# Softmax sums on four column groups with the inverse spread through DRAM, and a first layer whose second pass goes by token halves

**Trace summary.** How to read it: one execution, slowest core, us unless ns; L and a number is a source line. 1 busy time by engine, 2 the same in 40 slices (tenths; PEclk the granted TensorE clock), 3 DMA queues, 4 the chain that set the end, 5 groups by cost and what they waited for, 6 DMA issues and landing times.

```text
span 3130.3 us, 44135 instructions; the slowest of 8 cores (3124.9 to 3130.3 us)
## 1 busy us (share of the span) xinstructions
PE 2987.5 (95%) x13295; PEld 1286.3 (41%) x13564; DVE 2481.5 (79%) x2285; ACT 2282.5 (73%) x2383; POOL 121.8 (4%) x234
## 2 busy tenths in 40 slices
PE   7899999999999999999999999999999999999994
PEld 2334444444444444444444444444444334444441
DVE  3689999999999999999999999999999980000005
ACT  4578888888888888888888888888888881111110
POOL 0100000001000100010000000000000000000000
PEclk9899999999999999999999999999999999999997
DMA  8621032114110401141113112311320157533327
GB/s 243 112 34 18 18 52 37 18 18 62 27 19 18 71 18 18 25 65 23 20 31 58 19 25 39 50 18 18 49 40 11 32 141 177 136 68 68 70 52 275
DMA packets 61197, 179.15 MB, mean 57 GB/s; under 512 B 7976, under 2 KB 16296, under 8 KB 56360
## 3 DMA queue, kind: packets, MB, share of 16 engines
q0 software_dynamic: 33120, 104.99, 21.0%
q1 hardware_dynamic: 27848, 71.32, 7.0%
HBM read 251.11 MB, written 21.76 MB: 87 GB/s over the span
## 4 chain that ended last, share of the span: by engine, by line
PE 89%; ACT 4%; issue 3%; DVE 2%; DMA 1%; DVEq 0%; ACTq 0%; POOL 0%; SPq 0%; POOLq 0%
PE PC L432 17%; PE PB L415 15%; PE PA L415 13%; PE PX L402 13%; PE PX L432 8%; PE PB L471 7%; PE PA L471 7%; PE PX L444 2%; PE PX L441 2%; ACT PT L592 2%; DVE ACC L740 1%; ACT QC L592 1%; ACT RL L570 1%; ACT RL L566 1%; PE PX L286 1%
## 5 line engine op out<-in xcount | busy, mean ns | idle before, releaser
L740 DVE TENSOR_TENSOR ACC<-ACC,PT 128x1024 f32<-128x1024 f32 x1242 | 1451.0, 1216 | 46.9 <-ACT PT L592 36.2
L592 ACT ACTIVATE PT<-PA 128x1024 bf16<-128x1024 f32 x714 | 732.9, 1026 | 98.3 <-PE PA L415 61.8
L592 ACT ACTIVATE PT<-PB 128x1024 bf16<-128x1024 f32 x714 | 732.5, 1026 | 91.8 <-PE PB L415 58.6
L402 PE MATMUL PX<-XB,WQ 128*128 128x512 bf16 x1944 | 656.9, 379 | 17.6 <-ACT RL L566 15.4
L740 DVE TENSOR_TENSOR ACC<-ACC,QC 128x1024 f32<-128x1024 f32 x543 | 643.6, 1216 | 18.7 <-ACT QC L592 14.3
L415 PE MATMUL PB<-QC,KT 128*128 128x512 bf16 x2009 | 600.1, 378 | 28.1 <-ACT PT L592 13.9
L415 PE MATMUL PA<-QC,KT 128*128 128x512 bf16 x2005 | 599.3, 379 | 14.0 <-ACT PT L592 7.4
L432 PE MATMUL PC<-PT,VT 128*128 128x512 bf16 x1855 | 554.4, 379 | 2.0
L592 ACT ACTIVATE QC<-PA 128x1024 bf16<-128x1024 f32 x310 | 318.3, 1027 | 42.8 <-PE PA L415 32.1
L592 ACT ACTIVATE QC<-PB 128x1024 bf16<-128x1024 f32 x310 | 318.1, 1026 | 41.6 <-PE PB L415 29.7
L415 PEld LDWEIGHTS PB<-QC,KT 128*128 128x128 bf16 x2048 | 185.1, 97 | 315.2 <-issue 127.8
(11 more groups left out here) (208 smaller groups left out, 1580.3 us busy)
## 6 DMA issues: line engine op xcount, KB each, us to landing
WQ<-wq POOLq DMA_DIRECT2D x64, 512.0 KB, 5.4
XB<-wo POOLq DMA_DIRECT2D x32, 1024.0 KB, 8.4
KT<-kt POOLq DMA_DIRECT2D x64, 256.0 KB, 4.0
VT<-vt POOLq DMA_DIRECT2D x64, 256.0 KB, 3.9
QC<-x SPq DMA_DIRECT2D x20, 512.0 KB, 19.3
XB<-x SPq DMA_DIRECT2D x19, 512.0 KB, 8.1
QQ<-QQ SPq DMA_DIRECT2D x128, 64.0 KB, 2.2
y<-XB SPq DMA_DIRECT2D x10, 512.0 KB, 9.7
```

The lines of the kernel that those rows point to most:

```text
L402: mm = t.matmul(PQ, wq(h, j), half(xb(j), tt), start=(j == 0), stop=(j == DT - 1))
L592: sc.activation(pslot(s), SC[s % 2][:, :], AF.Exp, bias=-SHIFT, scale=ISQ).then_inc(aP, 1)
L740: v.tensor_tensor(acc(tt), acc(tt), pslot(s), ALU.add).then_inc(vAcc, 1)
```

**Old kernel.**

| | before |
|---|---|
| time, median of 3 runs | 3175.86 us |
| lowest and highest of them | 3131.47 and 3457.95 us |
| the profiled execution's own time | 3131.81 us |
| its span (slowest core; all 8: 3124.9 to 3130.3 us) | 3130.3 us |
| TensorE busy | 2987.5 us (95%) |
| VectorE busy | 2481.5 us (79%) |
| ScalarE busy | 2282.5 us (73%) |
| TensorE's share of the chain that ended last | 89% |

**Computes.**

```python
def ffn(x):                      # 8 experts of rank 16
    scores = 8 * softmax(x @ Wr.T + br)
    low = einsum('bsd,hrd->bshr', x, A)
    return 2 * einsum('bshr,hor,bsh->bso', low, B, scores)

def attn(x):                     # 32 heads of 128, 8 KV heads, 8192 keys
    q = rope((x @ Wq).reshape(heads))
    p = softmax(q @ K.T / sqrt(128))
    return (p @ V) @ Wo

x = x + 0.5 * ffn(layernorm(x))
x = x + attn(layernorm(x))
x = x + 0.5 * ffn(layernorm(x))
```

**Change tried.** Attention's sums: the 512 tokens of a unit are taken as four quarters of 128. Each quarter has its own matmuls, with 32 columns of ones, that write 32 PSUM partitions of their own (0, 32, 64, 96). The result is 128x128 in place of 128x512, with each row repeated 32 times. ScalarE takes logarithm and exponential of this smaller tile; SyncE writes one row of each quarter to DRAM and reads it back broadcast over 128 partitions, and the context is scaled 11 steps after a unit's end instead of 5. Step 29 of the first 56 units moves from VectorE's sum to TensorE's, and steps 29 and 30 are summed together.

The head: the column sums of the weights A are taken inside the first pass (from its tile 22 on) by 512 columns at a time; A comes in four pieces; B comes later, and its sum is taken by ScalarE. The second pass goes over the first half of the tokens for all 32 tiles and then over the second half, with four PSUM buffers of 512 columns, and the first query product of half 0 runs inside the second half's loop.

```diff
-NDVE = 30
+NDVE = 29
...
-    return n >= NDVE or (U == NU - 1 and n > NST // 2 and n % 2 == 1)
+    return n > NDVE or (n == NDVE and U < ULATE) or (
+        U == NU - 1 and n > NST // 2 and n % 2 == 1)
+
+
+
+
+ULATE = NU - 8
...
+    il_d = nc.dram_tensor("ilb", [2, 512], F32).ap()
...
+        def pe_weight_sums(t):
+            for c in range(8):
+                for k in range(2):
+                    t.matmul(PA[32 * k:32 * k + 1, 0:CH], ONES[:, 0:1],
+                             ATW[:, c * CH:(c + 1) * CH], start=(c == 0), stop=(c == 7))
+            t.matmul(PB[:, 0:DT * 10], ONES[:, :], WR1[:, :], start=True, stop=True).then_inc(tWS, 1)
+
         def pe_first_pass(t):
             t.wait_ge(vConst, 1)
-            t.wait_ge(dAT, 16)
             t.wait_ge(dWR, 16)
-            for j in range(DT):
-                for k in range(2):
-                    t.matmul(PA[32 * k:32 * k + 1, 0:128], ONES[:, 0:1], at(j),
-                             start=(j == 0), stop=(j == DT - 1))
-                mm = t.matmul(PA[:, 512:520], ONES[:, :], WR1[:, j * 10 + 1:j * 10 + 9],
-                              start=(j == 0), stop=(j == DT - 1))
-            mm.then_inc(tWS, 1)
             for p, i in enumerate(ORD1):
+                if p == 0 or i % 8 == 0:
+                    t.wait_ge(dAT[i // 8], 16)
+                if p == 22:
+                    pe_weight_sums(t)
                 t.wait_ge(vCast, p + 1)
                 pe_low(t, xb(i), i, p == 0)
...
+                t.wait_ge(vCh, 1)
+                t.matmul(half(PA, 0), ONESF[0:1, :], LGS[0:1, 0:CH], start=True, stop=False)
...
         def pe_second_pass(t):
             t.wait_ge(vLP, 1)
+            t.wait_ge(vBS, 1)
             for k in range(2):
-                t.matmul(half(PA, k), BSN[:, :], half(LP, k), start=True, stop=False)
-                mm = t.matmul(half(PA, k), NROW[:, :], LGS[0:1, k * CH:(k + 1) * CH],
-                              start=False, stop=True)
+                mm = t.matmul(half(PA, k), BSN[:, :], half(LP, k), start=False, stop=True)
             mm.then_inc(tM2, 1)
             t.wait_ge(aNM, 1)
-            for i in range(DT + 2):
-                if i < DT:
-                    if i == 1:
+
+            for u in range(2 * DT + 4):
+                if u < 2 * DT:
+                    hf, i = u // DT, u % DT
+                    if u == 2:
                         t.wait_ge(aG, 1)
-                    if i >= 3:
-                        t.wait_ge(vXB, i - 2)
-                    for k in range(2):
-                        t.matmul(half(OB[i % 3], k), bt(i), half(LP, k), start=True, stop=False)
-                        mm = t.matmul(half(OB[i % 3], k), ONES[:, :], half(NM, k),
-                                      start=False, stop=True)
-                    mm.then_inc(tO, 1)
-                if i >= 2:
-                    t.wait_ge(aSq2, i - 1)
-                    for k in range(2):
-                        mm = t.matmul(half(PX, k), ONES[:, :], half(SQ2[i % 2], k),
-                                      start=(i == 2), stop=(i == DT + 1))
-                    mm.then_inc(tVar, 1)
-
-        def pe_first_q(t):
-            t.wait_ge(vXB, DT)
-            for tt in range(2):
-                for j in range(DT):
-                    if tt == 0 and j % 16 == 0:
-                        t.wait_ge(dWQ[j // 16], 16)
-                    mm = t.matmul(half(PC, tt), wq(0, j), half(xb(j), tt),
-                                  start=(j == 0), stop=(j == DT - 1))
-                    if j in (15, 31):
-                        mm.then_inc(tQ, 1)
+                    if u >= 4:
+                        t.wait_ge(vXB, u - 3)
+                    t.matmul(OBH[u % 4], bt(i), half(LP, hf), start=True, stop=False)
+                    t.matmul(OBH[u % 4], ONES[:, :], half(NM, hf),
+                             start=False, stop=True).then_inc(tO, 1)
+                    if hf == 1 and 12 <= i < 28:
+                        pe_first_q(t, 0, 2 * i - 24, 2 * i - 22)
+                if u >= 4:
+                    w = u - 4
+                    t.wait_ge(aSq2, w + 1)
+                    t.matmul(half(PX, w // DT), ONES[:, :], SQ2H[w % 4], start=(w % DT == 0),
+                             stop=(w % DT == DT - 1)).then_inc(tVar, 1)
+
+        def pe_first_q(t, tt, j0, j1):
+            for j in range(j0, j1):
+                if tt == 0 and j % 16 == 0:
+                    t.wait_ge(dWQ[j // 16], 16)
+                if tt == 1:
+                    t.wait_ge(vXB, DT + j + 1)
+                mm = t.matmul(half(PC, tt), wq(0, j), half(xb(j), tt),
+                              start=(j == 0), stop=(j == DT - 1))
+                if j in (15, 31):
+                    mm.then_inc(tQ, 1)
...
-            if n == FIRST_PE[U]:
+
+            run = [m for m in (n - 1, n) if n == NDVE + 1 or m == n]
+            run = [m for m in run if on_pe(U, m) and (n > NDVE or U == NU - 1)]
+            if U == NU - 1 and n == NDVE + 1:
+                run = [n]
+            if run and run[0] == FIRST_PE[U]:
                 t.wait_ge(aQe, min(U + 4, NU))
                 if U > 0:
                     t.wait_ge(aLn, U)
+            for m in run:
+                for k in range(2):
+                    for g in range(4):
+                        t.matmul(PQ[32 * g:32 * g + 32, 0:128], ONES[:, 0:32],
+                                 quarter(half(pslot(IDX[U, m]), k), g),
+                                 start=(m == FIRST_PE[U] and k == 0), stop=False)
             if n == NST - 1:
                 t.wait_ge(vFold, U + 1)
-                t.matmul(PQ, ONESF[:, :], RL[:, :], start=False, stop=False)
-            if on_pe(U, n):
-                for k in range(2):
-                    mm = t.matmul(PQ, ONES[:, :], half(pslot(s), k),
-                                  start=(n == FIRST_PE[U] and k == 0), stop=(n == NST - 1 and k == 1))
-                if n == NST - 1:
-                    mm.then_inc(tL, 1)
+                for g in range(4):
+                    mm = t.matmul(PQ[32 * g:32 * g + 32, 0:128], ONESF[:, 0:32],
+                                  quarter(RL, g), start=False, stop=True)
+                mm.then_inc(tL, 1)
...
+            if F == 0:
+                sc.wait_ge(dBT, 16)
+                sc.activation(BT[:, :], BT[:, :], AF.Copy, accum_out=BSUM[:, :]).then_inc(aBS, 1)
...
         def ac_second_pass(sc):
             sc.wait_ge(tM2, 1)
-            sc.activation(NM, PA[:, :], AF.Copy).then_inc(aNM, 1)
-            for i in range(DT):
-                sc.wait_ge(vXB, i + 1)
-                if i >= 2:
-                    sc.wait_ge(tVar, i - 1)
-                sc.activation(SQ2[i % 2], xb(i), AF.Square).then_inc(aSq2, 1)
-            sc.wait_ge(tVar, DT)
-            sc.activation(TMP[:, :], PX[:, :], AF.Ln, bias=CST[:, 1:2],
+            sc.activation(NM, PA[:, :], AF.Copy, scale=-1.0 / (128 * D)).then_inc(aNM, 1)
+            for u in range(2 * DT):
+                sc.wait_ge(vXB, u + 1)
+                if u >= 4:
+                    sc.wait_ge(tVar, u - 3)
+                sc.activation(SQ2H[u % 4], half(xb(u % DT), u // DT), AF.Square).then_inc(aSq2, 1)
+                if u == DT + 16:
+                    ac_rstd(sc, 0)
+                if u == DT + 30:
+                    ac_q_evict(sc, 0)
+            ac_rstd(sc, 1)
+
+        def ac_rstd(sc, k):
+
+            sc.wait_ge(tVar, (k + 1) * DT)
+            sc.wait_ge(vXB, DT + 13)
+            sc.activation(RST[k], half(PX, k), AF.Ln, bias=CST[:, 1:2],
                           scale=1.0 / D).then_inc(aLv, 1)
-            sc.wait_ge(aLv, 1)
-            sc.activation(TMP[:, :], TMP[:, :], AF.Exp, scale=-0.5).then_inc(aRst, 1)
+            sc.wait_ge(aLv, k + 1)
+            sc.activation(RST[k], RST[k], AF.Exp, scale=-0.5).then_inc(aRst, 1)
 
         def ac_ln_sum(sc, U):
             sc.wait_ge(tL, U + 1)
-            sc.activation(RL[:, :], PQ, AF.Ln).then_inc(aLn, 1)
+            if U >= 2:
+                sc.wait_ge(dLW, 16 * (U - 1))
+            sc.activation(LR[:, :], PQ[:, 0:128], AF.Ln).then_inc(aLn, 1)
 
         def ac_inv_sum(sc, U):
             sc.wait_ge(aLn, U + 1)
-            sc.activation(RL[:, :], RL[:, :], AF.Exp, scale=-1.0).then_inc(aRL, 1)
...
         def dv_second_pass(v):
-            for i in range(DT):
-                v.wait_ge(tO, i + 1)
+            for u in range(2 * DT):
+                hf, i = u // DT, u % DT
+                v.wait_ge(tO, u + 1)
                 if i >= NXF:
-                    v.wait_ge(dX[i], 32)
-                v.tensor_tensor(xb(i), OB[i % 3][:, :], xslot1(i), ALU.add).then_inc(vXB, 1)
+                    v.wait_ge(dX[i], 32 + 16 * hf)
+                v.tensor_tensor(half(xb(i), hf), OBH[u % 4], xhalf(i, hf), ALU.add).then_inc(vXB, 1)
+            dv_rstd(v, 0)
+            dv_rope(v, 0)
+
+        def dv_rstd(v, k):
             v.wait_ge(dRC, 32)
-            v.wait_ge(aRst, 1)
```

(164 more changed lines are left out.)

**Outcome.** Run time went down by 2.3%.

The changed kernel takes 3059 us where the kernel before takes 3131 us: ratio 0.9771, 95% interval 0.9755 to 0.9787, so 72 us faster. The median of all its executions is 3259.51 us, because in two of the four the cores of one die ran at a lower granted clock (0.82 to 0.86 in place of 0.99), and such executions are left out of every comparison here. The profiled execution took 3059.18 us.

What follows compares the result with a forecast made beforehand. The prediction took TensorE and VectorE together to bound attention, and VectorE's adds to bound the head's second pass. Terms of 32 + 10 + 24 = 66 us from 3131 gave 3065 us, range 3015 to 3120.

Steps and rivals of the forecast that it cites:

- Attention was put at 42 us: In attention: 32 us from cheaper sums on TensorE over 64 units, plus some 10 us from the smaller logarithm.
- the head was put at 24 us: In the head: 14 us moved under the second pass, 4 us row broadcasts, 7 us earlier first pass, less 1 us.
- The shorter logarithm: In attention: a logarithm of a quarter of the size shortens the query product's wait for it, worth some 10 us.
- That a change pays in attention only if it relieves both engines: In attention: TensorE (2049 of 2100 us busy) and VectorE (2031) bound together, and this change relieves both.
- The estimate of 1.2 us for the new sums of a unit: In attention: TensorE's sums fall from 1.72 to about 1.2 us a unit, 0.5 us less in 64 units, 32 us.
- The output stage: Evidence that column groups run side by side: four matmuls of 512 columns take 0.32 us, in series 0.86.
- the inverse's way through DRAM waits for nobody: In attention: the inverse's DRAM way has six more steps before its use and waits for nobody; no cost counted.
- The shorter chain up to the second pass: In the head: float row broadcasts leave, 4 us; earlier first pass, perhaps 7 us; B's sum on ScalarE gives back 1 us.
- the 14 us for moving half of the query product and the rope's wait under the second pass: In the head: half the query product and the rope wait move under a second pass bound by VectorE's adds, 14 us.
- The way to the slower side: In attention: short matmuls in series take 3.2 us a unit, 96 us more, about 3200 us; slower by over 2%: 0.07.

**Why the prediction was right, and where its terms were wrong.**

The forecast was 3065 us, and 3059 us was measured. That the total came so close is luck: two errors stood against each other. Attention was put at 42 us and gave 68, and the head was put at 24 us and gave about 4.

**The main cause** is that the closing sums of a unit became cheap on TensorE, because their matmuls go to four column groups, each of which writes 32 PSUM partitions of its own. With four groups, 24 matmuls of 128 columns with bfloat16 inputs, counting both runs, and the float ones take 0.79 us of the chain; with the same matmuls all on one group they take 2.42 us, and the kernel 3181 us in place of 3059. With the changed head and the old sums the kernel took 3127 us, with the new sums 3086 us: 41 us. The shorter logarithm is in these 41 us; the query product's wait for it fell by 9 us between the two (14.4 to 5.3 us from 400 to 2500 us).

**That a change pays in attention only if it relieves both engines** was right for one half of the change and wrong for the other. The new sums relieve TensorE alone, and by themselves they gave 41 us. The relief of VectorE is the second part of the gain, and it does need the first. Moving the add of tile 29 from VectorE to TensorE costs 17 us with the old sums (3144 against 3127 us) and gains 27 us with the new ones (3059 against 3086 us). With the new sums and without the move VectorE was busy 493 of 500 us, where it had been 484 with the old sums: it became the next limit.

**The estimate of 1.2 us for the new sums of a unit** was a little high. Measured are 1.01 us with the gap at each of the two runs, so the saving against the 1.72 us before is 0.71 us and not 0.5, or 45 us in the 63 distances between 64 units and not 32. The distances shrank by 63 us together; these 45 us and 10 us of the logarithm leave 8 us that are not put down to one cause. The output stage, where four matmuls of 512 columns on four groups took 0.32 us and four in series would take an estimated 0.86, was the right evidence: the factor there is 2.7, and between one and four groups in attention it is 2.42/0.79 = 3.1. The Trainium skill, "TensorE: Matmul & The Clock Gate", Part 3 (Packing small matmuls), reports 2.38 times for three column tiles; these traces show a factor of the same kind, 3.1 on four groups, and none with three.

**The shorter logarithm** was put at 10 us. The wait of the query product for it fell from 15.4 to 5.7 us, and with all short matmuls on one group and 512 columns in the logarithm again it was back at 13.8 us. So this term held.

**That the inverse's way through DRAM waits for nobody** was wrong. It is so in 62 of 64 units, but near the end of attention its 2 KB write was issued behind 13 loads of 512 KB, took 16 us and stopped TensorE for 11.4 us, and behind the last unit it cost TensorE 1.5 us. With the write of the first of the two and its read issued ahead of the loads the kernel took 3050.5 us, 9 us less by the ratios. I had looked at the steps between a unit's end and its use, not at what else the same issuing engine has in flight.

**The head was put at 24 us and gave about 4 us** when run with the old attention. The shorter chain up to the second pass was sized about right: the pass began 8.2 us earlier in the changed kernel (6.9 with the old attention), against 10 us forecast. The failed term is the 14 us for moving half of the query product and the rope's wait under the second pass. It assumed that the pass is bound by VectorE's adds and that TensorE has room. The trace of the kernel before already shows the opposite: in the 48.9 us of its second pass TensorE was busy 46.0 us and VectorE 39.2. From the start of the pass to the first score TensorE was busy 59.7 of 62.7 us, and it has the same work in the changed kernel, 59.2 us. Work of TensorE moved under a pass that TensorE bounds could win only the 3 us that it stood idle.

The changed kernel did not win those either; it needs 65.1 us (90.26 to 155.33) where the old one needed 62.7 (98.46 to 161.15). Its trace shows where they went. In the first half a half tile takes 0.65 us, just as long as TensorE's three matmuls of 0.216 us for it; TensorE is busy all of these 23.6 us and VectorE 21.8. In most of the 16 half tiles that carry two query matmuls each, TensorE has five matmuls of 0.216 us, 1.08 us, and sets the pace; VectorE waits 0.39 us in each of these. The query weights, whose buffers hold x until the second half begins, are asked for only at 113.86 us and land 9 us later; TensorE waits 3.1 us for them with work piled up behind. At the end the swap for rope took 6.86 us beside the loads of keys and values, against 5.40 before. TensorE had the other half of the query product to do meanwhile, and waited 1.8 us for rope.

**The way to the slower side**, short matmuls in series, was sized by 3.2 us a unit and 3200 us in all. Forced onto one group, the matmuls took 2.4 us of a unit and the kernel 3181 us. The mechanism was real; it is the groups that avoid it.

**What to carry to other kernels.**

A reduction whose result needs few rows can be cut along its free axis into quarters with their own column groups; the same matmuls then took a third of TensorE's time. When two engines are equally full, make the work cheap on one of them first and then move a piece of the other's over: here the move alone lost 17 us and after the cheaper sums gained 27. A small transfer that someone waits for has to be issued ahead of bulk loads, and work put "under" a loop has to be counted on the engine that will do it, tile by tile: here that engine was busy for 94% of the loop already.

**What the hardware showed that I had not expected.**

Sixteen matmuls of 128 columns took 0.37 us also when four in a row went to the same column group, against 0.34 us with the groups in turn, and 1.00 us when all were on one group. So the order of issue hardly matters as long as all four groups have work in the run; how TensorE does this no run here shows. A run of 16 on four groups costs 21 ns a matmul with its weight load, so it is not four times faster than the 62 ns on one group.
